# A graph network's count table: loading its blocks in pieces, and starting the next dense pass early

### Which function is being tuned?

```python
h = x @ W_pre + b_pre
loop_mask = (src != dst).astype(h.dtype)[:, None]
for l in range(3):
    msgs = h[src] * loop_mask
    agg = jax.ops.segment_sum(msgs, dst, num_segments=6250)
    x_neigh = agg @ W_conv[l] + b_conv[l]
    h = jnp.concatenate([x_neigh, h], axis=-1) @ W_upd[l] + b_upd[l]
    h = jax.nn.relu(h)
```

### What does the change do?

Block loads of the first pass are issued strip by strip: in step s of the counting SyncE also loads one strip of 98 KB, as soon as it is stored (`load_strip`), and the semaphores count 17 arrivals for a block of 16 strips (`block_in`). The first pass starts at step 428 and not 440. In the two steps after the last block of passes 0 and 1, where only the last new rows and next rows are left, TensorE does the first 46 (`FRONT`) of the 49 products of the next pass's first two blocks; the last 3 of each come when the next pass begins, and each burst of 46 waits for just the `q_low` that it needs.

```diff
-FIRST_AT = 440
+FRONT = BLOCKS - 3
+FIRST_AT = 428
...
-        def strips_in(u):
-            return min((u + 1) * SPB + ES_TILES, BSLOTS - 1)
-        def load_at(u):
-            return strips_in(u) + BODY
+        def strip_in(k):
+            return min(k + 1 + ES_TILES, BSLOTS - 1)
+        def block_in(n):
+            return sum(16 * (1 + (VB_COLS[m] // STRIP if m < VB else 1)) for m in range(n % ABLK, n + 1, ABLK))
...
+            def load_row(n):
                 if n >= ABLK:
                     sp.wait_ge(agg_done, n - ABLK + 1)
...
                 sp.dma_start(real_row[:, n % ABLK, :], real_d[u:u + 1, :].broadcast_to([P, P])).then_inc(a_in[n % ABLK], 16)
+            def load_strip(k):
+                u, i = divmod(k, SPB)
+                if i == 0:
+                    load_row(u)
+                for t in range(strip_in(k) - BODY + 1 if k == 0 else strip_in(k), strip_in(k) + 1):
+                    sp.wait_ge(strip_out[t % BODY], 16 * (t // BODY + 2))
+                sp.dma_start(a_blk[u % ABLK][:, i * STRIP:(i + 1) * STRIP].rearrange("p (o r) k -> p o (r k)", o=1), A_d[:, k:k + 1, :]).then_inc(a_in[u % ABLK], 16)
...
                 sp.dma_start(A_d[:, bass.ds(rows[b], 1), :], strips[:, b:b + 1, :]).then_inc(strip_out[b], 16)
-                if loaded < VB and s == load_at(loaded):
-                    load_block(loaded)
-                    loaded += 1
-            for n in range(loaded, LAYERS * VB):
+                if 0 <= s - strip_in(0) - BODY < STRIPS:
+                    load_strip(s - strip_in(0) - BODY)
+            for k in range(BSLOTS - strip_in(0) - BODY, STRIPS):
+                load_strip(k)
+            for n in range(VB, LAYERS * VB):
                 load_block(n)
...
-                dve.wait_ge(a_in[b], 32 * (n // ABLK + 1))
+                dve.wait_ge(a_in[b], block_in(n))
...
                 if first == 0:
+                    if n >= VB:
+                        pe.wait_ge(q_low, CHUNKS + n // VB * BLOCKS - (BLOCKS - FRONT if u < 2 else 0))
                     pe.wait_ge(unlooped, n + 1)
...
                 if 0 <= u < VB:
                     if i % HOTS == HOTS - 1:
                         block_products(u, BLOCKS * (i + 1 - HOTS) // SPB, BLOCKS * (i + 1) // SPB)
+                elif VB <= u < VB + 2 and i == 0:
+                    block_products(u, 0, FRONT)
...
                     if u < VB:
-                        block_products(l * VB + u, 0, BLOCKS)
+                        block_products(l * VB + u, FRONT if u < 2 else 0, BLOCKS)
+                    elif l < LAYERS - 1:
+                        block_products((l + 1) * VB + u - VB, 0, FRONT)
```

More of the change, by code:

```diff
@@ L532, in load_block @@
                     sp.dma_start(rows_view(5), io["x"].rearrange("(b p) d -> p b d", p=P)).then_inc(ld_x2, 16)
+                u = n % VB
                 sp.dma_start(real_row[:, n % ABLK, :], real_d[u:u + 1, :].broadcast_to([P, P])).then_inc(a_in[n % ABLK], 16)
+            def load_strip(k):
[5 more added lines that the diff above has]
+                sp.dma_start(a_blk[u % ABLK][:, i * STRIP:(i + 1) * STRIP].rearrange("p (o r) k -> p o (r k)", o=1), A_d[:, k:k + 1, :]).then_inc(a_in[u % ABLK], 16)
+            def load_block(n):
+                u = n % VB
+                k = VB_COLS[u] // STRIP
+                load_row(n)
                 sp.dma_start(a_blk[n % ABLK][:, 0:VB_COLS[u]].rearrange("p (g r) k -> p g (r k)", r=STRIP), A_d[:, u * SPB:u * SPB + k, :]).then_inc(a_in[n % ABLK], 16)
@@ L537, in _ @@
             sp.wait_ge(st_plan, 64)
-            loaded = 0
             for s in range(BSLOTS):
```

### What did one profiled run look like?

How to read it: one execution, slowest core, us unless ns; L and a number is a source line. 1 busy time by engine, 2 the same in 40 slices (tenths; PEclk the granted TensorE clock), 3 DMA queues, 4 the chain that set the end, 5 groups by cost and what they waited for, 6 DMA issues and landing times.

```text
span 5712.3 us, 104696 instructions
## 1 busy us (share of the span) xinstructions
PE 4965.2 (87%) x27719; PEld 3591.5 (63%) x27720; DVE 3632.3 (64%) x9506; ACT 2710.3 (47%) x7037; POOL 1839.0 (32%) x1948
## 2 busy tenths in 40 slices
PE   5889999999999997888888887688888888899998
PEld 3447777778888884444444444566666665677775
DVE  7987777754433435666666667455555555588886
ACT  4654444421111116666676666322222222488885
POOL 0000000001100004666666665566666666111111
PEclk9999999999999998888888888899999999999999
DMA  4455565555545542111111111333333333233330
GB/s 97 155 169 190 186 201 188 192 185 197 200 171 206 194 163 56 44 46 44 45 45 45 45 44 45 84 87 86 86 86 87 88 86 86 74 117 137 139 126 29
DMA packets 389108, 650.09 MB, mean 114 GB/s; under 512 B 91667, under 2 KB 330221, under 8 KB 363706
## 3 DMA queue, kind: packets, MB, share of 16 engines
q1 hardware_dynamic: 331370, 526.22, 27.9%
q0 software_dynamic: 57424, 120.01, 8.7%
HBM read 511.57 MB, written 134.42 MB: 113 GB/s over the span
## 4 chain that ended last, share of the span: by engine, by line
PE 52%; another core or an unknown queue 12%; DVE 11%; issue 9%; DMA 6%; ACT 4%; DVEq 3%; SPq 1%; POOL 1%; ACTq 0%; POOLq 0%
PE ps L1722 17%; PE ps L1843 12%; PE ps L1981 8%; DMA A_d<-scaled 6%; PE ps L1757 5%; PE ps L1842 2%; PE ps L1644 2%; DVE rg L1041 1%; DVE onehot L828 1%; DVE planes L1141 1%; DVE tabs L1305 1%; ACT ps L1526 1%; DVEq L460 1%; PE ps L1626 1%
## 5 line engine op out<-in xcount | busy, mean ns | idle before, releaser
L1722 PE MATMUL ps<-planes 128*128 128x384 bf16 (+1 forms) x7350 | 1255.9, 328 | 2.8 <-issue 1.4
L608 POOL DMA_INDIRECT rg<-tab_L,tabs x832 | 805.0, 967 | 1078.6 <-DMA tab_L<-planes 589.1
L1722 PEld LDWEIGHTS ps<-planes 128*128 128x128 f16 (+1 forms) x7350 | 1038.9, 143 | 163.8 <-issue 13.6
L1479 ACT ACTIVATE scaled<-onehot,rg 128x128 f32<-128x128 f32 x2912 | 893.8, 388 | 407.4 <-PE ps L1843 194.0
L1843 PE MATMUL ps<-scaled,rg 128*128 128x512 f32 x1664 | 1032.0, 714 | 0.0
L1842 PEld LDWEIGHTS ps<-rg,onehot 128*128 128x128 f32 x1664 | 344.4, 216 | 755.7 <-issue 423.9
L1423 ACT ACTIVATE scaled<-ps 128x392 f16 x1184 | 540.2, 497 | 515.9 <-PE ps L1757 389.1
L1041 DVE TENSOR_SCALAR rg<-onehot,tabs 128x392 f16<-128x392 f16 x2368 | 622.7, 320 | 199.7 <-PE ps L1757 189.0
L838 DVE TENSOR_TENSOR planes<-planes,ps 128x128 f32 x832 | 239.0, 287 | 571.9 <-remote 458.5
L1981 PE MATMUL ps<-tabs,planes 128*128 128x256 f32 x2450 | 588.3, 392 | 12.6 <-DVE tabs L1305 10.3
L1141 DVE TENSOR_TENSOR planes<-planes,ps 128x512 f32 x832 | 571.2, 687 | 20.7 <-issue 12.3
(11 more groups left out here) (273 smaller groups left out, 6965.7 us busy)
## 6 DMA issues: line engine op xcount, KB each, us to landing
planes<-A_d SPq DMA_DIRECT2D x196, 1568.0 KB, 8.4
A_d<-scaled SPq DMA_DIRECT2D x1184, 98.0 KB, 1.9
planes<-rows_d SPq DMA_DIRECT2D x209, 256.0 KB
rg<-tab_L,tabs POOLq DMA_INDIRECT x1248
planes<-tab_L,tabs POOLq DMA_INDIRECT x416
real_row<-real_d SPq DMA_DIRECT2D x200, 32.0 KB, 4.6
planes<-w_d SPq DMA_DIRECT2D x209, 9.0 KB
tab_L<-planes SPq DMA_DIRECT2D x7, 476.0 KB, 3.1
```

What stands on the lines that cost most here:

```text
L608: pool.indirect_dma_start(ring[:, q * GROUP + g, 0:width], None, table[:, :], bass.IndirectOffsetOnAxis(idxT[:, at:at + 1], 0)).then_inc(g ...
L1479: last = act.activation(scaled[:, s % 4, m * P:(m + 1) * P], onehot[:, q % 2, g, :], ACT.Copy, scale=ring[:, s, D + m:D + m + 1])
L1722: last = pe.matmul(ps_agg(u), a_blk[n % ABLK][:, 0:w, k], q_rows[n // VB % 2][:, k].rearrange("p t n -> p (t n)"), start=(k == 0), stop=(k ...
```

### What were the times without the change?

| | before |
|---|---|
| time, median of 3 runs | 5703.39 us (5697.36 to 5707.51) |
| the profiled execution | 5714.06 us, span 5712.3 us |
| TensorE busy over the span | 4965.2 us (87%) |
| products of table blocks (L1722), 7350 | 1255.9 us |
| copies of strips by ScalarE (L1423), 1184 | 540.2 us |
| block loads planes<-A_d, 196 of 1568 KB | 8.4 us from issue to landing |
| strip stores A_d<-scaled, 1184 of 98 KB | 1.9 us from issue to landing |

### What was predicted before the run?

TensorE was taken to set the pace where the change acts, with SyncE becoming the pace or nearly so; -14 us for the queue, +3 for slowed steps, -2 for the start and -9 for borders gave -22, about 5680 us, range 5645 to 5712.

### What happened to the run time?

The kernel now needs 1.7% more time.

The changed kernel took 5804.61 us (median of 8 runs, 5789.27 to 5814.8) against 5704.36 us of the kernel before (8 runs): a ratio of 1.0174, 95% interval 1.0163 to 1.0186, so 100 us slower. The profiled execution took 5805.91 us.

The account below looks back on a forecast made before the run.

Parts of the forecast that it names:

- SyncE would become the pace or nearly so: Counting steps during the dense pass: with two transfers to issue, SyncE needs 0.96 to 1.06 us a step.
- a third of the time TensorE lost behind the big loads: Counting, 440 to 1200 us: of TensorE's 41.3 us standing still for ScalarE's strip copies, a third is gained, -14 us.
- 0.63 us for a store: SyncE before the dense pass: a store with its registers costs about 0.63 us, from 247 us by 391 stores.
- The queue behind the big loads: Strip stores queue behind 1,568 KB block loads; 98 KB pieces remove that, and a step would take 1.00 us if all came back.
- The steps ahead of the dense pass: Steps between 400 and 428 ran at about 0.66 us and slow down, about +3 us.
- The borders: Between passes: half of TensorE's idle time and lost clock is gained, 4 to 5 us a border, -9 us in all.
- The strongest way to a loss: Counting: a piece costs SyncE 0.45 us with its semaphore wait, a step takes 1.08 us, total about 5718 us; slower 0.14.
- The earlier start: First pass starting 12 steps earlier: twelve steps of products move under cheaper steps, -2 us.

### Why was the prediction wrong?

- **The main cause, and the term that was mis-sized.** The prediction said that SyncE would become the pace or nearly so, with 0.96 to 1.06 us a step, and that a third of the time TensorE lost behind the big loads would still be won, 14 us. SyncE, which issues a store and a load in each of these steps, did become the pace, but at 1.193 us a step: 545 strips in 650 us, where the kernel before stored 608 (1.069). Over the 756 steps from 428 to 1184 the difference of 0.124 us is 94 us, nearly the whole measured loss of 100 us (5804.61 against 5704.36). The term that was too small is what a piece adds to SyncE's step. The prediction had 0.63 us for a store, taken from the stretch ahead of the dense pass, where it holds (0.52 us from store to store where several were ready, 0.08 for the row numbers, 0.03 for long issues); to it the prediction added the bare issue of a load, 0.33 to 0.43 us. The piece and what came with it cost 0.56 us: 0.43 for its issue, 0.05 for the gap ahead of it, 0.01 because the store's issue became longer (0.345 us for 0.332), 0.03 for the row of real nodes that each block needs, and 0.04 because long issues, of up to 2.2 us, took 0.07 us of a step and not 0.03. At the upper end of its own range, 1.06 us, SyncE would just have kept the old pace; the rest is the loss.
- **Issues, not bytes.** The kernel before with one more store of 8 KB in each of these steps took 5834.31 us, 1.033 of the kernel before. The change with pieces of four strips, the same bytes in a quarter of the loads, took 5658.78 us, 0.9925 of the kernel before. The Trainium skill, DMA: Bandwidth & Descriptors, section "Issuing engines are not separate DMA queues", says that the time on the sequencer to initiate a transfer is usually small relative to the transfer itself. The trace agrees for one transfer (0.43 us of 2.6 us until it landed), but the issues of one engine add up, and here their sum set the pace. The same page's section "Rules for kernel authors" advises to coalesce many small transfers. From 98 to 392 KB the runs agree: 392 KB landed in 4.0 us, 98 KB in 2.6 us, and an issue held SyncE 0.34 and 0.43 us. The largest load was not the best here, though: the kernel with 392 KB pieces (with the early start and the early products) was 0.75% faster than that with whole blocks of 1568 KB, behind which the stores queue. More issues also meant more packets (161,759 in 650 us, 98,585 before), but the transfer engines were no busier than in the faster kernel (0.65 against 0.69), and SyncE's issues (476 us) and the gaps between them, with the row numbers in them (174 us), filled the whole 650 us.
- **The queue behind the big loads was read rightly, and its price too.** With pieces of four strips TensorE's wait for ScalarE fell from 37.1 to 0.5 us in 650 us, and a step took 1.006 us, the 1.00 us that the prediction gave for a free queue. A strip's store landed in 4.1 us among whole blocks and in 2.8 us among pieces of four. With single pieces that wait was gone too, 0.5 us, and a store landed in 2.4 us; but the prediction counted a third of the 41 us as a gain on top, and that was the wrong step: once SyncE had no time over, TensorE waited 71.9 us for VectorE instead, which waited for pieces.
- **The steps ahead of the dense pass** were counted as 3 us of loss. The 28 steps from 400 to 428 took 23.0 us before, 0.82 us each and not the 0.66 that was assumed (the first whole block load falls within them), and 31.8 us after, 9 us more.
- **The borders**, where one dense pass ends and the next begins. The prediction took half of the idle time and of the lost clock as gained, 9 us. The early products alone gave a ratio of 1.0001 (0.9988 to 1.0015), at most 7 us. They fill the wait for the last sum, but put new ones behind it: at the first border TensorE's idle times were 4.28 us and not 3.97, and the granted clock still had a mean of 0.66 over the 10 us that follow (1250 to 1260), so part of them ran at the lower level, 1.2 GHz. At the second, three large loads came due at once and left a gap of 6.97 us. The prediction looked only at the waits that the early products fill, not at what two blocks held open keep waiting.
- **The strongest way to a loss** that the prediction named, a piece that costs SyncE 0.45 us, was the right mechanism, but with 1.08 us a step and 5718 us it came to a seventh of the real loss (14 of 100 us); the chances put only 0.14 on slower.
- **The earlier start** was counted as 2 us of gain. It is worth much more in company of the pieces: without early products, single pieces with the start at step 440 cost 3.6%, with the start at 428 1.9% (each against the kernel before on its own chip), because at 440 SyncE waited 75.3 us in 650 for a buffer that was not yet free. The change would have been worse without it.

### What carries over to other kernels?

When a transfer is cut in pieces, first add up the issuing engine's steps: take the start-to-start time of two issues that waited for nothing, not the length of an issue, and add register loads and the long issues. If that sum passes the pace of the busiest engine, cut less finely; here sixteen pieces a block lost 1.7% and four won 0.75%. Issuing the pieces from another engine was not tried. Work pulled ahead over a border holds its buffers open, so look at which loads then come due together.

### What did the runs show of the hardware?

- An issue of SyncE costs the same for 8 KB and 98 KB: 0.43 us, and 0.48 with its gaps, when stores to the table lie between.
- The length of an issue differs with what the engine issues just before it, and not with the size: stores took 0.333 us in the kernel before and 0.345 with an issue right behind another, loads of 392 KB behind a gap of 0.17 us or more 0.345 us, loads of 98 KB 0.05 us behind another issue 0.430, of 1568 KB 0.05 us behind another 0.42. Why stays open.
- Behind the load of x, an issue held SyncE for 9.2 us in the kernel before, where the last block load had gone out 7.7 us ahead of that of x, and for 15.0 us with the early products, where it had gone out 0.65 us ahead.
- TensorE's granted clock over the counting was 0.99 of full speed before, 0.94 when SyncE set the pace, and 1.00 when TensorE stood still for 11 us of 650: it fell where the idle times grew. SyncE's issues filled its time there, so nothing points to the clock as their cause.
